# Layer-norm scales moved from GpSimd to ScalarE, two residual sums moved to accumulating transfers

## What was changed

- The four operations of scale and bias leave GpSimd: ScalarE takes Ln(var/256 + eps), then Exp(-0.5 * that), then four products mean * scale, for all three norms.
- beta is added to the residual, and the normed o to that, by accumulating transfers of 512 KB that GpSimd starts (slots 4 and 8).
- u * D leaves ScalarE (slot 13) for GpSimd (slot 13). gamma * o stays on GpSimd, in slot 7 after the slot's first product.
- The norm of x moves on ScalarE from slots 13 and 14 to slots 2 to 4, its load from slot 2 to slot 1; the norm of t is split: sums at the end of slot 9, squares, scale and result in slot 10.

```diff
+            def scale_and_bias(idx, g):          # on ScalarE
+                act.wait_ge(ln_spread[idx], g + 1)
+                act.activation(ln_tmp[:, idx, :], ln_var[:, idx, :], ACT.Ln, scale=1.0 / DM,
+                               bias=consts[:, idx, 0:1]).then_inc(ln_step[idx], 1)
+                act.wait_ge(ln_step[idx], 2 * g + 1)
+                act.activation(ln_scale[:, idx, :], ln_tmp[:, idx, :], ACT.Exp, scale=-0.5).then_inc(ln_step[idx], 1)
+                act.wait_ge(ln_step[idx], 2 * g + 2)
+                for tile in range(TILES):
+                    ins = act.activation(ln_bias[:, idx, tile:tile + 1], ln_mean[:, idx, tile:tile + 1], ACT.Identity,
+                                         scale=ln_scale[:, idx, tile:tile + 1])
+                ins.then_inc(ln_affine[idx], 1)
...
-                    if mix and s == 9:
-                        act.wait_ge(t_ready, f + 1)
-                        statistics(LN_T, f, t_acc[1 - par], t_t[1 - par])
+                    if mix and s == 10:
+                        centre_and_spread(LN_T, f, t_acc[1 - par], o_n)
+                        scale_and_bias(LN_T, f)
                     decays(s, 1)
...
                     if mix and s == 5:
-                        centre_and_spread(LN_O, f, o_n, t_t[1 - par])
+                        centre_and_spread(LN_O, f, o_n, by_tile(t_t[1 - par]))
+                        scale_and_bias(LN_O, f)
...
                     if mix and s == 9:
+                        act.wait_ge(t_ready, 16 * (f + 1))
+                        sums(LN_T, t_acc[1 - par], o_n)
+                    if mix and s == 10:
                         normalise(LN_T, f, o_n, t_acc[1 - par]).then_inc(ln_out[LN_T], 1)
...
-                    if project and s == 13:
-                        act.wait_ge(comp_added, 16 * (p + 1))
-                        for d in range(DC):
-                            ins = act.activation(yacc[1 - par][:, d, :], u[:, d, :], ACT.Identity,
-                                                 scale=vec[:, V_D + d:V_D + d + 1])
-                        ins.then_inc(skip_ready, 1)
-                    if ahead and s == 13:
+                    if ahead and s == 2:
                         act.wait_ge(x_loaded, 16 * (k + 3))
-                        statistics(LN_C, k + 2, x_in, t_t[par])
-                    if ahead and s == 14:
+                        sums(LN_C, x_in, by_tile(t_t[1 - par]))
+                    if ahead and s == 3:
+                        centre_and_spread(LN_C, k + 2, x_in, by_tile(t_t[1 - par]))
+                        scale_and_bias(LN_C, k + 2)
+                    if ahead and s == 4:
                         normalise(LN_C, k + 2, x_in, x_in).then_inc(ln_out[LN_C], 1)
...
         def _(pool):
-            def scale_and_bias(idx, g):
...
                     if mix and s == 4:
                         pool.wait_ge(res_loaded, 16 * (f + 1))
-                        pool.tensor_tensor(t_acc[1 - par][:, :, :], t_acc[1 - par][:, :, :], beta,
-                                           ALU.add).then_inc(affine, 1)
-                    if mix and s == 7:
-                        pool.wait_ge(ln_out[LN_O], f + 1)
-                        pool.tensor_tensor(o_n[:, :, :], o_n[:, :, :], gamma, ALU.mult).then_inc(affine, 1)
-                    if mix and s == 8:
-                        pool.wait_ge(affine, 2 * f + 2)
-                        pool.tensor_tensor(t_acc[1 - par][:, :, :], t_acc[1 - par][:, :, :], o_n[:, :, :],
-                                           ALU.add).then_inc(t_ready, 1)
+                        pool.dma_start(t_acc[1 - par][:, :, :], beta, accum_op=ALU.add).then_inc(beta_added, 16)
...
-                    if mix and s == 6:
-                        scale_and_bias(LN_O, f)
-                    if ahead and s == 14:
-                        scale_and_bias(LN_C, k + 2)
                     if scan:
                         product(k, s, 0)
                         add(k, yacc[par], s, 0)
-                    if mix and s == 9:
-                        scale_and_bias(LN_T, f)
+                    if mix and s == 7:
+                        pool.wait_ge(ln_out[LN_O], f + 1)
+                        pool.tensor_tensor(o_n[:, :, :], o_n[:, :, :], gamma, ALU.mult).then_inc(affine, 1)
+                    if project and s == 13:
+                        for d in range(DC):
+                            ins = pool.tensor_scalar(yacc[1 - par][:, d, :], dtu[1 - par][:, d, :],
+                                                     vec[:, V_D + d:V_D + d + 1], None, ALU.mult)
+                        ins.then_inc(skip_ready, 1)
+                    if mix and s == 8:
+                        pool.wait_ge(affine, f + 1)
+                        pool.wait_ge(beta_added, 16 * (f + 1))
+                        pool.dma_start(t_acc[1 - par][:, :, :], o_n[:, :, :],
+                                       accum_op=ALU.add).then_inc(t_ready, 16)
```

More of the change, by code:

```diff
@@ L28 @@
 NE = 8
-ROOT_DM = DM ** 0.5
 KC, DC = DM // P, DI // P
@@ L82, in build @@
         bn = sb("bn", [P, 2, 2, NE, KC])
-        consts = sb("consts", [P, 6, TILES])
+        consts = sb("consts", [P, 4, TILES])
         half_bn = sb("half_bn", [P, NE * KC])
@@ L104, in build @@
         ln_var = sb("ln_var", [P, 3, TILES])
-        ln_tmp = sb("ln_tmp", [P, 3, 2, TILES])
+        ln_tmp = sb("ln_tmp", [P, 3, TILES])
         ln_scale = sb("ln_scale", [P, 3, TILES])
@@ L144, in build @@
         skip_ready, dtu_ready, z_ps, zs_ready = map(sem, ["skip_ready", "dtu_ready", "z_ps", "zs_ready"])
-        gated, op_ps, o_copied, affine, t_ready, tt_ps, tt_ready, lg_ps, lg_step, sm_exp, w_done = map(
-            sem, ["gated", "op_ps", "o_copied", "affine", "t_ready", "tt_ps", "tt_ready", "lg_ps", "lg_step", "sm_exp", "w_done"])
+        gated, op_ps, o_copied, beta_added, affine, t_ready, tt_ps, tt_ready, lg_ps, lg_step, sm_exp, w_done = map(
+            sem, ["gated", "op_ps", "o_copied", "beta_added", "affine", "t_ready", "tt_ps", "tt_ready", "lg_ps", "lg_step", "sm_exp", "w_done"])
         ln_summed[1] = o_copied
@@ L223, in body @@
                         if not first(k, 2):
-                            sp.wait_ge(t_ready, f)
+                            sp.wait_ge(t_ready, 16 * f)
                         if not first(k, 3):
@@ L227, in body @@
                         sp.dma_start(tiled(t_acc[1 - par]), x_rows(xv, f)).then_inc(res_loaded, 16)
-                    if s == 2 and project and not (isinstance(k, int) and k == NG - 2):
+                    if s == 1 and project and not (isinstance(k, int) and k == NG - 2):
                         sp.wait_ge(xt_ps, 2 * (k + 2))
@@ L477, in centre_and_spread, with sums @@
                 act.activation(ln_mean[:, idx, :], ln_sum[:, idx, :], ACT.Identity,
-                               scale=-1.0 / (DM * ROOT_DM)).then_inc(ln_centre[idx], 1)
+                               scale=-1.0 / DM).then_inc(ln_centre[idx], 1)
                 act.wait_ge(ln_centre[idx], g + 1)
                 for tile in range(TILES):
-                    ins = act.activation(by_tile(unused)[:, tile, :], tiles[:, tile, :], ACT.Square,
-                                         scale=1.0 / ROOT_DM, bias=ln_mean[:, idx, tile:tile + 1],
+                    ins = act.activation(unused[:, tile, :], tiles[:, tile, :], ACT.Square,
+                                         bias=ln_mean[:, idx, tile:tile + 1],
                                          accum_out=ln_var[:, idx, tile:tile + 1])
                 ins.then_inc(ln_spread[idx], 1)
+            def scale_and_bias(idx, g):
[9 more added lines that the diff above has]
+                ins.then_inc(ln_affine[idx], 1)
             def by_tile(a):
                 return a[:, :, :].rearrange("p c (h d) -> p (c h) d", d=DM)
-            def statistics(idx, g, tiles, unused):
+            def sums(idx, tiles, unused):
                 for tile in range(TILES):
-                    act.activation(by_tile(unused)[:, tile, :], tiles[:, tile, :], ACT.Identity,
+                    act.activation(unused[:, tile, :], tiles[:, tile, :], ACT.Identity,
                                    accum_out=ln_sum[:, idx, tile:tile + 1]).then_inc(ln_summed[idx], 1)
-                centre_and_spread(idx, g, tiles, unused)
             def exp_and_ln():
@@ L621, in body @@
                         act.wait_ge(e_ready, 2 * p + n + 1)
-                        act.activation(w2, e2, ACT.Identity, scale=-1.0, bias=consts[:, 5, 0:1]).then_inc(w_ready, 1)
+                        act.activation(w2, e2, ACT.Identity, scale=-1.0, bias=consts[:, 3, 0:1]).then_inc(w_ready, 1)
                     if mix and s == 9:
+                        act.wait_ge(t_ready, 16 * (f + 1))
+                        sums(LN_T, t_acc[1 - par], o_n)
+                    if mix and s == 10:
                         normalise(LN_T, f, o_n, t_acc[1 - par]).then_inc(ln_out[LN_T], 1)
@@ L647, in _ @@
             act.wait_ge(x_loaded, 16)
```

(17 more changed lines are left out.)

## What the kernel has to compute

```
x = x + LN(mamba(LN(x))) * gamma + beta      # mamba over the 128 steps of time, 512 channels, 16 states
t = x
t = t + sum_e w_e * expert_e(LN(t))          # 8 experts of three 256x256 layers, w = softmax(mean(LN(t)) @ Wr + br)
# inside mamba: u = silu(conv4(W_in x)); dt = softplus(...); h_t = h_{t-1} * exp(dt A) + dt B u; y = sum_s h C + u * D
```

## Where the time went without the edit

| what | before |
|---|---|
| median of 3 runs (lowest, highest) | 4946.81 us (4945.79, 4953.83) |
| the profiled execution: its own time; its span | 4947.23 us; 4945.0 us |
| busy: VectorE, PE, GpSimd, ScalarE | 91%, 83%, 81%, 72% |
| DMA, busy share of the 16 engines in 2555 to 2704 us | 0.81 |
| accumulating transfers' queue, share of 16 engines | 62.1% for 604.05 MB |
| yacc<-hbuf, 512 KB, issue to landing, median | 5.7 us |
| dt<-yacc and dt<-zs, 1024 KB, median | 10.0 and 10.1 us |
| x_in and t_acc loads, 512 KB, median | 6.0 and 6.2 us |
| TensorE clock granted in 2555 to 2704 us | 0.95 |

### One profiled run, no edit

How to read it: one execution, slowest core, us unless ns; L and a number is a source line. 1 busy time by engine, 2 the same in 40 slices (tenths; PEclk the granted TensorE clock), 3 DMA queues, 4 the chain that set the end, 5 groups by cost and what they waited for, 6 DMA issues and landing times.

```text
span 4945.0 us, 45551 instructions
## 1 busy us (share of the span) xinstructions
PE 4125.9 (83%) x13184; PEld 2397.2 (48%) x13184; DVE 4477.6 (91%) x5290; ACT 3561.6 (72%) x6434; POOL 3992.4 (81%) x2681
## 2 busy tenths in 40 slices
PE   3358888888888888888888888888888888888899
PEld 1125455455555455555455545455545545555555
DVE  4989999999999999999999999999999999999951
ACT  4667777777777777777787777788777777777653
POOL 3888888888888888888888888888888888888860
PEclk7669999999999999999999999999999999999999
DMA  4887778778778878778878778878777877777850
GB/s 137 177 170 166 161 170 176 167 165 170 162 166 176 173 161 173 165 163 172 175 162 173 164 160 174 175 167 171 163 162 170 178 168 166 165 161 164 174 111 9
DMA packets 262507, 801.34 MB, mean 162 GB/s; under 512 B 31264, under 2 KB 31536, under 8 KB 253552
## 3 DMA queue, kind: packets, MB, share of 16 engines
q0 software_dynamic: 156672, 604.05, 62.1%
q1 hardware_dynamic: 105584, 194.39, 13.4%
HBM read 176.52 MB, written 17.83 MB: 39 GB/s over the span
## 4 chain that ended last, share of the span: by engine, by line
DVE 26%; POOL 23%; issue 16%; ACT 12%; DMA 12%; PE 11%; SPq 0%; POOLq 0%; DVEq 0%; ACTq 0%
POOL hbuf L834 15%; DMA yacc<-hbuf 12%; DVE hbuf L712 11%; DVE dbu_ps L702 6%; DVE dtu L688 4%; PE f_ps L257 4%; ACT da L470 3%; POOL yacc L844 3%; PE r_ps L310 2%; PE r_ps L299 2%; DVE t_acc L670 2%; ACT dtu L590 2%; DVE dtu L751 2%; PE f_ps L291 1%; POOL o_n L867 1%
## 5 line engine op out<-in xcount | busy, mean ns | idle before, releaser
L834 POOL TENSOR_TENSOR hbuf<-hbuf,c_s 128x1024 f32<-128x1024 f32 x1024 | 2724.9, 2661 | 26.2 <-DVE hbuf L712 25.6
L712 DVE TENSOR_TENSOR_SCAN hbuf<-da,dbu_ps 128x512 f32<-128x512 f32 x2048 | 2377.6, 1201 | 181.8 <-DMA yacc<-hbuf 173.7
L470 ACT ACTIVATE da<-dt,vec 128x508 f32<-128x508 f32 x2048 | 1347.2, 708 | 22.2 <-DVE hbuf L712 21.3
L844 POOL DMA_DIRECT2D yacc<-hbuf x1024 | 907.0, 886 | 555.2 <-POOL hbuf L834 281.8
L257 PE MATMUL f_ps<-t_t,w_s 128*128 128x512 f32 x2048 | 1088.6, 667 | 297.3 <-DVE t_acc L670 273.4
L702 DVE TENSOR_TENSOR dbu_ps<-dtu,b_ps 128x512 f32<-128x512 f32 x2048 | 1315.6, 681 | 2.7 <-PE b_ps L252 0.7
L510 ACT ACTIVATE h<-f_ps,bn 128x512 f32<-128x512 f32 x1024 | 784.6, 769 | 678.5 <-PE f_ps L257 675.6
L291 PE MATMUL f_ps<-wo_s,h 128*128 128x256 f32 x4096 | 1041.8, 383 | 0.9 <-ACT h L510 0.9
L257 PE MATMUL f_ps<-h,w_s 128*128 128x512 f32 x2048 | 937.8, 595 | 27.9 <-DVE t_acc L670 27.1
L291 PEld LDWEIGHTS f_ps<-wo_s,h 128*128 128x128 f32 x4096 | 744.5, 192 | 195.8 <-issue 114.6
L257 PEld LDWEIGHTS f_ps<-t_t,w_s 128*128 128x128 f32 x2048 | 412.0, 208 | 809.4 <-issue 406.0
(11 more groups left out here) (87 smaller groups left out, 3390.3 us busy)
## 6 DMA issues: line engine op xcount, KB each, us to landing
yacc<-hbuf POOLq DMA_DIRECT2D x1024, 512.0 KB, 5.7
c_s<-c_hbm SPq DMA_DIRECT2D x512, 256.0 KB, 3.6
dt<-yacc POOLq DMA_DIRECT2D x32, 1024.0 KB, 10.0
dt<-zs POOLq DMA_DIRECT2D x32, 1024.0 KB, 10.1
x_in<-in_x SPq DMA_DIRECT2D x32, 512.0 KB, 6.0
t_acc<-in_x SPq DMA_DIRECT2D x32, 512.0 KB, 6.2
out_y<-t_acc SPq DMA_DIRECT2D x32, 512.0 KB, 5.8
w_s<-in_w SPq DMA_DIRECT2D x2, 2048.0 KB, 9.8
```

Of the source, the lines that this page charges most:

```text
L470: ins = act.activation(by_time(da[s % 2][:, d, :], 1), by_time(dt[par][:, d, :], 1), ACT.Exp, scale=a_neg[:, d, s:s + 1])
L712: dve.tensor_tensor_scan(hbuf[s % 2][:, c, :], da[s % 2][:, c, :], dbu_ps[:, c % 2, :], 0.0, ALU.mult, ALU.add).then_inc(scan_done, 1)
L834: pool.tensor_tensor(h, h, c, ALU.mult).then_inc(hp_done, 1)
L844: pool.dma_start(y, h, accum_op=ALU.add).then_inc(y_moved[half], 16)
```

## Measured

About level: a run takes 0.26% less time than it did.

The kernel after takes 4934.11 us (median of 12 runs, 4930.24 to 4940.29) against 4947.53 us before (12 runs on the same chips): ratio 0.9974, 95% interval 0.9965 to 0.9982, 13 us less. The profiled execution took 4934.07 us, its span is 4932.1 us.

What follows compares the result with a forecast made beforehand. VectorE, busy 91% of the span, was taken to bound the kernel. 5 us back less 1.3 us given back made 3.7 us per group, 118 us in 32 groups: 4828 us, range 4765 to 4905.

Steps and rivals of the forecast that it cites:

- GpSimd runs late, and that makes the sums late: From slot 6 on, GpSimd's late products delay the transfers into yacc; dt<-yacc and its sums would start some 4 us earlier.
- VectorE, no longer kept waiting, sets the pace; 5 of 6.5 us come back: Mid-run, VectorE waits 6.5 us per group for the sums; some 5 us return and VectorE then sets the pace.
- u*D costs GpSimd a few us, about what the small operations gave back: Slot 13: u * D moved to GpSimd costs it a few us, about what the removed small operations gave back.
- ScalarE's added operations cost 1.3 us per group, in the wait for its row copy: Slot 5: six ScalarE operations of about 0.2 us and two waits lengthen VectorE's row-copy wait by about 1.3 us per group.
- The norm of x falls where ScalarE idles: The moved norm of x falls where ScalarE idles for PE; no cost was counted for it.
- The added transfers land in time: The two added transfers, 512 KB each, land ahead of sums needed a slot or more later.
- The rival named: Added transfers in a queue already 62.1% busy hold the sums up, so nothing comes back: 5030 us; chance of slower 0.12.
- Its other half: ScalarE's added operations at both norms cost VectorE 2.6 us per group, within the 5030 us case; chance of slower 0.12.

## Review

### Why the direction was right and the size wrong

The forecast was 4828 us (4765 to 4905); the kernel took 4934 us, after 4947 us before. The main cause of the small gain: VectorE got back what GpSimd's lateness had cost it, but the same change cost it nearly as much elsewhere in the group. A group has 16 slots, one per state; a slot runs from the first scan of one state to that of the next. In the mean of 26 groups, slots 8 to 11 became 4.9 us shorter, with the wait for the sums of the products gone from them. Slots 12 to 15 became 2.2 us longer, slots 6 and 7 1.5 us, slots 1 to 4 0.4 us. A group went from 147.3 to 146.5 us, so the direction was right by a narrow margin. All waits of VectorE together went from 7.2 to 7.6 us; what came back is 1.3 us from four operations of VectorE that stood less behind GpSimd's products. The forecast was 3.7 us per group.

Step by step:

- "GpSimd runs late, and that makes the sums late": right. Its wait for o's squares and the small operations are gone, the transfer dt<-yacc starts 5.9 us earlier in the group (forecast: some 4), and the 5.2 us that VectorE waited for the sums, nearly all in slots 8 to 13, are gone from there.
- "VectorE, no longer kept waiting, sets the pace; 5 of 6.5 us come back": this is the step that failed. The 6.5 us came from four groups; over 26 it is 5.2. Slots 8 to 11 did give 4.9 us, but VectorE did not set the pace behind them. In slots 12 to 15 it met a new wait for the router (1.2 us per group), a new one for sums that are late behind u*D (1.5 us) and a longer product dtu*dt (2.8 to 3.9 us). The router is the plain case of a wait that was hidden: its last matmul ended 0.8 us later in the group, but VectorE came 2.5 us earlier. Where one of these was taken away, another grew. Leaving out part of ScalarE's softplus and of o's norm output, behind which the experts wait, ended VectorE's wait of 1.9 us for the experts at the end of slot 9 and gave nothing (4943.5 against 4934 us), because VectorE's next operation grew from 3.0 to 4.8 us.
- "u*D costs GpSimd a few us, about what the small operations gave back": mis-sized, a term put at nothing. It takes 6.45 us in one piece; ScalarE took 2.55 us, and the small operations given back in that slot were 2.0 us. With u*D back on ScalarE the kernel took 4908.4 us, 26 us less, about half of it in the first groups: the new wait in slot 15 went, slots 1 to 4 were as short as before the change, but slots 12 to 15 together stayed as long, since two operations of VectorE then stood 1.5 us longer behind GpSimd's products. With u*D alone moved in the kernel before, it took 5157.3 us, 215 us more.
- "ScalarE's added operations cost 1.3 us per group, in the wait for its row copy": right there, but not all of it. They hold the decays for 1.3 us, and slots 6 and 7 grew by 1.5 us. But softplus and the experts follow the row copy (ScalarE's copy of the projected rows). The experts came later by it: VectorE was at the end of slot 9 at the same time in the group in both kernels, and waited 1.9 instead of 0.8 us. With scale and bias cut short the kernel took 4905.2 us, 29 us less; with the squares of two norms left out as well, 4894.8 us, 39 us less, and slots 6 and 7 were back at their 17.0 us of before.
- "The norm of x falls where ScalarE idles": right. With u*D back on ScalarE, slots 1 to 4, where this norm now is, took 37.8 us as before.
- "The added transfers land in time": right. With the sums done by GpSimd instead the kernel took 4946.0 us, 12 us more.
- Not in the forecast at all: the start and the end of the run, 7.0 and 5.1 us longer, half of what the middle gained (25.0 us).
- The rival named, that the transfers' queue would hold the sums up, did not come about: the wait for them fell from 5.2 to 2.0 us per group, and was 2.0 us also with the added transfers taken out. Its other half, 2.6 us per group for ScalarE's operations, came close in size: 1.5 us in slots 6 and 7 and 1.0 us more of waiting for the experts in slot 9.

A second loss of VectorE was in no term of the forecast, since the profile shows it as busy time. Its four operations with both operands in SBUF do not run to their end while a product of GpSimd runs: they end at a fixed time behind its end, 2.16 us for the two of 128x2048 and 0.04 us for the two of 128x16. Free of it the four take 4.9 us together (2.28, 2.28, 0.17 and 0.17 us); they took 10.2 us per group before and 8.9 us after, so this loss was as large as the wait for the sums, and most of it stayed. As the product of a half starts when VectorE's scans of that half are done, an early GpSimd starts it just as VectorE comes to dtu*dt, the one of the four that grew. Reading one operand of the two long ones from PSUM, in the kernel with the experts' wait ended, took them from 4.77 and 3.80 us to 2.28 us each and the kernel from 4943.5 to 4882.2 us, with half of the gain going back into the wait for the sums. It works the other way as well: some 0.7 of the 2.7 us by which t's scale held a product, and which the forecast counted as GpSimd's own work, was GpSimd standing behind VectorE's compensation.

The Trainium skill (SBUF — State Buffer, Who interferes with whom) states that a VectorE instruction with two SBUF inputs contends with a GpSimd instruction that reads SBUF, and that the lock is exclusive. The traces agree for GpSimd's products, with the fixed 2.16 us. They do not for u*D on GpSimd, which reads SBUF too: with u*D alone moved in the kernel before, VectorE's 128x16 product for the experts' shares lay inside one of u*D's operations of 1.84 us in 28 groups and took 0.17 or 0.18 us in 26 of them. There the measurement decides.

It stays open how much each of the waits that remain would give alone: cutting o's and t's squares and scales and moving u*D back together gave 64 us (4870.6 us), still short of the 118 us forecast, and no run took all of them away at once. No run put t's norm back to its old slots either, so its share in the wait for the router is not shown.

### What to carry to other kernels

Before counting a wait of the busiest engine as gain, list what else it would meet if it came earlier: a short wait in the trace of before may be short only because a longer one stands in front of it. An operation added to a chain is paid again further down, wherever another engine meets that chain. An operation that takes several times what its size asks is a wait in disguise; add such excess to the waits, and see which engine's operation it ends behind. In this kernel a helper engine that was late was dear and one that was early was worth little, so work moved to it is priced in its own measured time, first groups and last groups included.

### What the runs showed of the hardware

- On GpSimd one multiplication of 128x512 by a scalar per partition takes 1.84 us, four together 6.45 us; a product of two tensors of 128x1024 takes 2.6 us. The Trainium skill (GPSIMD Engine Reference, Engine selection) calls one-input operations roughly line-rate beside VectorE; here one of 512 elements takes 1.84 us, while VectorE's product of 512 elements takes 0.68 us, and the measurement decides.
- Two operands in SBUF make a VectorE operation wait for the end of a product of two tensors that GpSimd is running: 128x16 operations took 0.6 to 2.3 us on average in the runs above against 0.17 us free, the 128x2048 ones up to 4.8 us against 2.28 us with one operand from PSUM or with no product beside them. The profile shows this as busy time, not as a wait.
- It holds the other way round too: a 128x4 operation of GpSimd took 1.24 instead of 0.50 us behind VectorE's compensation. It does not hold to the end of GpSimd's multiplication by a scalar per partition: inside one of these of 1.84 us, the 128x16 product ran in 0.17 or 0.18 us in 26 of 28 groups.
- An accumulating transfer of 512 KB from a row broadcast over four tiles landed in 7.7 us and one from a plain tile in 7.1 us (medians of the page), beside 5.7 us for the sums of the products.
